# Second tile of an attention kernel: key blocks added on VectorE, row sums by four products, a new order of values, sums, projections and deltas

## The diff under test

The second tile's two blocks of probabilities are added on VectorE into key_sums (laid over q_stack, so the loads of the stack now also wait for the sums), and TensorE makes the row sums from it with four products in place of eight. The second tile's values come first, and its sums behind the projection of the first tile. The high deltas of the first tile then stand between the two projections. VectorE makes the high routed values (u_hi) before the second tile's inverse sums. The sum of chosen vectors goes to the free half of the bank of the keys. It holds for steps that have both A and F, seven of them; the first batch's attention keeps its way.

```diff
@@ -56,10 +56,10 @@
     u += [("A", "pv", 0), ("A", "pv", 1)] + [("A", "st", n) for n in range(8, 12)]
     u += [("-", "none", n) for n in range(4, 6)]
     u += [("N", "qkT", 0), ("N", "qkT", 1), ("N", "qkT", 2)]
-    u += [("A", "pv", 2), ("A", "pv", 3), ("F", "vsum", 0)]
+    u += [("A", "pv", 3), ("A", "pv", 2), ("A", "proj", 0)]
 
     u += [("-", "none", n) for n in range(6, 9)]
-    u += [("A", "proj", 0), ("A", "proj", 1), ("A", "yT", 0), ("A", "yT", 1)]
+    u += [("A", "proj", 1), ("-", "none", 9), ("A", "yT", 0), ("A", "yT", 1)]
     return u
 
 
@@ -208,6 +208,7 @@
                     for k in range(2))
 
         block_maxima = nc.alloc_sbuf_tensor_at("block_maxima", [P, TILES, GROUP, P], F32, offset=at_stack)
+        key_sums = nc.alloc_sbuf_tensor_at("key_sums", [P, KV, GROUP * P], F32, offset=at_stack)
         flat_stack = q_stack[:, :, :].rearrange("p h s -> p (h s)")
         shift = flat_stack[:, TILES * DIM:2 * TILES * DIM].rearrange("p (t n q) -> p t n q", t=TILES, n=GROUP)
         ones_r = flat_stack[:, 2 * TILES * DIM:2 * TILES * DIM + P]
@@ -215,6 +216,10 @@
         banks = [ctx.enter_context(nc.psum_tensor(f"bank{k}", [P, 512], F32)) for k in range(BANKS)]
         acc = [ctx.enter_context(nc.psum_tensor(f"acc{t}", [P, 512], F32)) for t in range(TILES)]
 
+        def chosen_bank():
+
+            return bank("qkT", 2)[:, SEQ:]
+
         def bank(kind, n, b=None):
 
             if isinstance(b, int) and (b, kind, n) in FIRST_BANK:
@@ -236,6 +241,8 @@
             yT_lo_ready=2, maxed=32, norms_taken=1, routed=1, row_stats=2, stat_step=8, q_step=6, q_normed=2, shift_ready=1, k_step=5, q_roped=2, k_roped=1, picked=4,
             vsum_ready=1, sums_taken=2, norm_step=4, quotient_ready=2, o_lo_ready=2, v_lo_ready=1, u_hi_ready=2, q_lo_ready=2, k_lo_ready=1,
             x1_ready=2, y_step=4, rms_ready=1, var_ready=2, y_ready=2, out_ready=2, route_step=5, sum_step=2,
+
+            key_summed=2,
 
             biased=1, masked=8, rooted=1, y_rooted=2, u_lo_ready=2)
         ONCE = ("const_loaded", "trig_loaded", "expand_loaded", "vectors_loaded", "gates_loaded", "w_hi_done",
@@ -284,7 +291,7 @@
                 "st": lambda n: ("exp_done", n + 1), "maskT": lambda n: ("chosenT_ready", 1),
                 "spread": lambda n: ("spread_ready", n + 1),
                 "pv": lambda n: (("sums_taken", "quotient_ready")[n % 2], n // 2 + 1),
-                "vsum": lambda n: ("v_lo_ready", 1), "qkT": lambda n: ("k_lo_ready", 1) if n == 2 else ("q_lo_ready", n + 1),
+                "qkT": lambda n: ("k_lo_ready", 1) if n == 2 else ("q_lo_ready", n + 1),
                 "proj": lambda n: ("x1_ready", n + 1)}
         AHEAD = {"A": 0, "F": -1, "N": 1}
 
@@ -404,6 +411,8 @@
                 if "N" in here:
                     wait(sp, "k_lo_ready", i + 1)
                     wait(sp, "q_lo_ready", i + 1)
+                    if "F" in here:
+                        wait(sp, "pv_done", i)
                     for g in range(KV):
                         stack_queries(sp, g)
                         stack_keys(sp, g, f"stacked{g}")
@@ -597,15 +606,22 @@
                                                start=True, stop=True)
                     ins.then_inc(S["spread_done"], 1)
 
-                def attend(u):
+                def attend(u, summed=False):
 
                     t, with_values = u // 2, u % 2
                     if u == 0:
                         wait(pe, "values_loaded", i)
-                    if not with_values:
+                    if u in (0, 3 if summed else 2):
                         wait(pe, "masked", i, 4 * (t + 1))
                         wait(pe, "exp_done", i, (4, 12)[t])
                     ps = take("pv", u)
+                    if summed and u == 2:
+                        wait(pe, "key_summed", f)
+                        for g in range(KV):
+                            ins = nc.tensor.matmul(ps[g * HD:(g + 1) * HD, :], ones[:, :], key_sums[:, g, :],
+                                                   start=True, stop=True, skip_group_check=True)
+                        ins.then_inc(S["pv_done"], 1)
+                        return
                     for kb in range(t + 1):
                         for g in range(KV):
                             pr = probs1[:, g, kb, :] if t else probs0[:, g, :]
@@ -618,17 +634,18 @@
 
                     if not A:
 
-                        ps = take("vsum", 0)
+                        wait(pe, "spread_ready", f, 3)
                         for j in range(ROUTES):
                             if j % 2 == 0:
                                 wait(pe, "picked", f, j // 2 + 1)
-                            ins = nc.tensor.matmul(ps[:, 0:SEQ], spread_sum, vecs[:, j, :], start=(j == 0),
+                            ins = nc.tensor.matmul(chosen_bank(), spread_sum, vecs[:, j, :], start=(j == 0),
                                                    stop=(j == ROUTES - 1))
                         ins.then_inc(S["vsum_done"], 1)
                         return
                     wait(pe, "vsum_ready", f)
-                    ps = take("vsum", 0)
-                    nc.tensor.matmul(ps[:, 0:SEQ], spread_sum, ssqT[:, :], start=True, stop=True
+                    if N:
+                        wait(pe, "k_hi_ready", n)
+                    nc.tensor.matmul(chosen_bank(), spread_sum, ssqT[:, :], start=True, stop=True
                                      ).then_inc(S["vsum_done"], 1)
 
                 def qk_transposed(u, n=n):
@@ -749,19 +766,19 @@
                 if F and A:
                     base(1, 11, 12)
                 if A:
-                    attend(2)
-                    attend(3)
+                    attend(3, True)
                 if F:
                     chosen_sum()
                     if not A:
                         base(1, 5, 12)
                 if A:
                     project(0)
-                    project(1)
+                    attend(2, True)
                 if F:
                     pe.wait_ge(S["w_b_low"], 4)
                     delta_high(0)
                     if A:
+                        project(1)
                         delta_high(1)
                         y_transposed(0)
                     delta_low(0)
@@ -918,7 +935,7 @@
                     quotient_hi(0)
                 if "F" in here:
                     wait(act, "vsum_done", f)
-                    nc.scalar.copy(v_hi[:, :], bank("vsum", 0)[:, 0:SEQ]).then_inc(S["v_hi_ready"], 1)
+                    nc.scalar.copy(v_hi[:, :], chosen_bank()).then_inc(S["v_hi_ready"], 1)
                 if "A" in here:
                     quotient_hi(1)
                     for t in range(TILES):
@@ -1105,10 +1122,10 @@
 
             sums = scratch[:, 0, :]
 
-            def inverse_sums(b, t):
-
-
-                wait(dve, "pv_done", b, 2 * t + 1)
+            def inverse_sums(b, t, summed=False):
+
+
+                wait(dve, "pv_done", b, 4 if summed and t else 2 * t + 1)
                 if t:
                     wait(dve, "quotient_ready", b, t)
                 dve.transpose(sums, bank("pv", 2 * t, b)[:, :]).then_inc(S["sums_taken"], 1)
@@ -1134,7 +1151,7 @@
 
             def v_low(f):
                 wait(dve, "v_hi_ready", f)
-                dve.tensor_tensor(v_lo[:, :], bank("vsum", 0)[:, 0:SEQ], v_hi[:, :].bitcast(F32), ALU.subtract
+                dve.tensor_tensor(v_lo[:, :], chosen_bank(), v_hi[:, :].bitcast(F32), ALU.subtract
                                   ).then_inc(S["v_lo_ready"], 1)
 
             def spread_v(k, to, of, ready):
@@ -1167,7 +1184,7 @@
                     wait(dve, "proj_done", b, t + 1)
                     if t == 0:
                         wait(dve, "res_loaded", b)
-                    dve.scalar_tensor_tensor(out=x_res[:, t, :], in0=bank("proj", t)[:, :], scalar=gates[:, 0:1],
+                    dve.scalar_tensor_tensor(out=x_res[:, t, :], in0=bank("proj", t, b)[:, :], scalar=gates[:, 0:1],
                                              in1=x_res[:, t, :], op0=ALU.mult, op1=ALU.add
                                              ).then_inc(S["x1_ready"], 1)
                     wait(dve, "x1_ready", b, t + 1)
@@ -1285,19 +1302,29 @@
                 if "A" in here:
                     inverse_sums(i, 0)
                     quotient(i, 0)
+                if "A" in here and "F" in here:
+                    settled_wait(dve, "masked", i)
+                    settled_wait(dve, "st_done", i)
+                    for k in range(2):
+                        gs = slice(2 * k, 2 * k + 2)
+                        settled_wait(dve, "exp_done", i, 2 * KV + 2 * k + 2)
+                        dve.tensor_tensor(key_sums[:, gs, :], probs1[:, gs, 0, :], probs1[:, gs, 1, :], ALU.add
+                                          ).then_inc(S["key_summed"], 1)
                 if "A" in here:
-                    inverse_sums(i, 1)
                     quotient_lo(i, 0)
-                    quotient(i, 1)
```

(10 more changed lines are left out.)

## What the kernel has to compute

```python
# attention, q = layernorm(x), k = v = ctx
q = _rms_norm(q, q_norm_w); k = _rms_norm(k, k_norm_w)
...
scores = jnp.einsum('bgnqd,bgkd->bgnqk', qg, k) * scale
scores = jnp.where(causal, scores, -1e+30)
attn = jax.nn.softmax(scores, axis=-1)
out = jnp.einsum('bgnqk,bgkd->bgnqd', attn, v)
...
x = x + jnp.tanh(g_xattn[0]) * (out @ w_out.T)
# adapters, on h = layernorm(x)
vecs = jnp.einsum('arh,bsh->bsar', A, h)
_, idx = jax.lax.top_k(jnp.linalg.norm(vecs, axis=-1), 4)
routes = jax.nn.one_hot(idx, 64).sum(-2) / 4
v = jnp.einsum('bsa,bsar->bsr', routes, vecs)
delta = jnp.einsum('bsa,ajr,bsr->bsj', routes, B, v)
x = x + jnp.tanh(g_ffn[0]) * (h @ W.T + bias + delta)
```

## Where the time went without the edit

| | |
|---|---|
| time, median of 3 | 470.68 us (469.63 to 471.29) |
| profiled execution | 469.97 us, span 468.2 us |
| granted TensorE clock, mean | 0.981 |
| PE busy | 428.2 us, 91% |
| DVE busy | 365.3 us, 78% |
| ACT busy | 166.9 us, 36% |
| POOL busy | 120.9 us, 26% |

### Its profile

One profiled execution on the slowest core, in us unless ns is written; L12 is line 12 of the kernel. 1 busy time (PEld: TensorE's weight loads), 2 busy tenths in 40 slices (PEclk: granted clock), 3 DMA queues, 4 the chain that ended last, 5 costly groups with the idle time before them and its releaser, 6 DMA issues.

```text
span 468.2 us, 8713 instructions
## 1 busy us (share of the span) xinstructions
PE 428.2 (91%) x2785; PEld 332.0 (71%) x2785; DVE 365.3 (78%) x1120; ACT 166.9 (36%) x306; POOL 120.9 (26%) x125
## 2 busy tenths in 40 slices
PE   0685767999999999999999999999999999899997
PEld 0551557748985789658984899668974898478875
DVE  5999869988888888788888889788868963785062
ACT  1594423460328013540337023621346012711320
POOL 1094059222024022402204122403222202411100
PEclk9998859999999999999999999999999999999999
DMA  6991953103521153104610152105310350101001
GB/s 216 408 296 47 190 125 104 59 1 72 143 68 45 25 133 111 57 0 100 169 58 0 42 136 91 57 0 123 103 46 1 79 133 17 45 2 45 1 0 46
DMA packets 23094, 39.76 MB, mean 85 GB/s; under 512 B 4160, under 2 KB 11424, under 8 KB 23072
## 3 DMA queue, kind: packets, MB, share of 16 engines
q1 hardware_dynamic: 20096, 29.36, 22.9%
q10 hardware_dynamic: 2176, 6.98, 3.8%
q0 software_dynamic: 800, 3.15, 3.5%
HBM read 21.40 MB, written 4.19 MB: 55 GB/s over the span
## 4 chain that ended last, share of the span: by engine, by line
PE 83%; DVE 7%; SPq 3%; DMA 2%; ACT 2%; issue 1%; POOL 0%; ACTq 0%; DVEq 0%
PE bank L447 28%; PE acc L447 28%; PE bank L613 8%; PE bank L470 5%; PE bank L580 4%; PE bank L642 2%; PE bank L544 2%; DMA x_out<-in_qw 2%; SPq L261 2%; PE bank L596 1%; SPq L266 1%; ACT probs L796 1%; PE bank L458 1%; DVE probs L1063 1%; PE bank L631 1%
## 5 line engine op out<-in xcount | busy, mean ns | idle before, releaser
L1063 DVE CUSTOM_DVE_ANT_0 probs<-bank,const 128x128 f32<-128x128 f32 (+1 forms) x248 | 73.7, 353 | 16.4 <-PE bank L470 15.0
L1367 POOL TENSOR_SCALAR_AFFINE_SELECT probs<-probs 128x512 f32<-128x512 f32 x64 | 46.7, 780 | 79.2 <-ACT probs L796 79.2
L796 ACT ACTIVATE probs<-bank 128x512 f32<-128x512 f32 x94 | 48.7, 612 | 27.8 <-PE bank L580 27.4
L1375 POOL TENSOR_TENSOR r_rms<-r_rms,minus_half 128x1 f32<-128x1 f32 x16 | 21.6, 1347 | 130.9 <-DVE r_rms L1178 130.9
L877 ACT ACTIVATE probs<-bank 128x512 f32<-128x512 f32 x32 | 19.1, 597 | 92.4 <-PE bank L447 92.4
L814 ACT CAST yT_hi<-bank 128x512 fp32r<-128x512 f32 x16 | 9.4, 587 | 95.1 <-PE bank L458 95.1
L447 PE MATMUL bank<-yT_hi,w_a_hi 128*128 128x256 f32 x256 | 41.5, 285 | 0.0
L447 PE MATMUL bank<-yT_hi,w_a_lo 128*128 128x256 f32 x256 | 41.5, 285 | 0.0
L447 PE MATMUL bank<-yT_lo,w_a_hi 128*128 128x256 f32 x256 | 41.4, 284 | 0.0
L470 PE MATMUL bank<-k_stack,q_stack 96*128 96x128 f32 (+1 forms) x224 | 31.6, 285 | 7.0 <-DMA k_stack<-k_lo 4.4
L447 PEld LDWEIGHTS bank<-yT_hi,w_a_hi 128*128 128x128 f32 x256 | 35.7, 192 | 0.1
(11 more groups left out here) (170 smaller groups left out, 867.0 us busy)
## 6 DMA issues: line engine op xcount, KB each, us to landing
q_stack<-q_hi SPq DMA_DIRECT2D x56, 128.0 KB, 2.3
x_next<-in_x SPq DMA_DIRECT2D x8, 512.0 KB, 4.0
x_res<-in_x SPq DMA_DIRECT2D x8, 512.0 KB, 3.5
out<-x_out SPq DMA_DIRECT2D x16, 256.0 KB, 2.1
q_stack<-q_lo SPq DMA_DIRECT2D x28, 128.0 KB, 2.3
w_a_in<-in_weights ACTq DMA_DIRECT2D x1, 2048.0 KB, 14.5
w_b_in<-in_weights ACTq DMA_DIRECT2D x1, 2048.0 KB, 28.1
w_a_lo<-in_weights POOLq DMA_DIRECT2D x1, 2048.0 KB, 15.1
```

The source lines that it names most:

```text
L796: nc.scalar.activation(to, bank("st", u, i)[:, :], ACT.Exp).then_inc(S["exp_done"], 1)
L1063: dve.tensor_tensor_reduce(slot, ps[:, k * SEQ:k * SEQ + keys], mask[:, 2 * P - keys:2 * P], 1.0, LOWEST, ALU.add, ALU.max, to).then_inc(S ...
L1367: pool.affine_select(out=block_, in_=block_, compare_op=ALU.is_ge, fill=0.0, base=0, pattern=[[0, GROUP], [1, P]], channel_multiplier=-1). ...
L1375: pool.tensor_tensor(r_rms[:, t:t + 1], r_rms[:, t:t + 1], minus_half[:, 0:1], ALU.pow).then_inc(S["y_rooted"], 1)
```

## Measured

New time over old: 1.0164, so slower.

| | before | after |
|---|---|---|
| time, median | 470.15 us of 4 runs (469.24 to 471.29) | 478.42 us of 4 runs (477.27 to 479.40) |
| ratio | | 1.0164, 95% interval 1.0141 to 1.0188 |
| span of the profiled execution | 468.2 us | 477.4 us |
| PE busy | 428.2 us | 427.3 us |
| DVE busy | 365.3 us | 381.6 us |

The change costs 8.3 us. VectorE is busy 16.3 us longer, about what its two additions in each of seven batches take, and TensorE only 0.9 us less. The chain of the earlier trace rows no longer holds only products: in the kernel after, it runs through GpSimd and VectorE ahead of the low deltas (start, duration, what, in order of time; short pieces between these rows are left out).

A forecast was written before the change was run, and what follows sets the result against it. The prediction took TensorE to bound the kernel where the change acts, with VectorE's added delay then making it wait. 470.7 us + 8.4 for six batches - 0.9 for the last attention batch = 478.2 us, range 472.0 to 483.5.

The forecast's parts named there:

- TensorE bounds this stretch: Where the change acts, TensorE's back-to-back products set the time; dropping half the second tile's row sums saves it 0.89 us.
- VectorE pays 2.4 us: Two 128x1024 additions per batch cost VectorE 2.4 us; only 0.91 us was idle, so it falls about 1.5 us behind.
- Room of 0.75 us for u_lo and 0.3 us for the second normalized tile: Slack in the steady stage before TensorE needs each: u_lo for low deltas, the second normalized tile for its transposes' weights.
- TensorE waits 1.6 us for u_lo and then briefly for the second tile: TensorE comes 0.89 us earlier, VectorE 1.5 us later; after these waits the batch ends 1.2 to 1.5 us later.
- The later transfers of the stack would be mostly hidden: Q_stack transfers start 1.5 us later, but the batch's same delay mostly hides that shift.
- Six batches at 1.4 us, 8.4 us: Six batches carry the full load, each ending 1.4 us later, adding 8.4 us.
- The last attention batch saves 0.9 us: There VectorE has no next batch to split and sat idle 2.47 us, so TensorE's saving stands: 0.9 us.
- The sum: Whole-kernel forecast: 470.7 us, plus 8.4 for six batches, less 0.9 for the last attention batch, gives 478.2 us.

## Review

### Why the prediction was right in the time, and where its reasons held only in part

The change makes the kernel 8.3 us slower, from 470.15 to 478.42 us (ratio 1.0164, 1.0141 to 1.0188). The main cause, worth 6.79 us over six batches in the profiled executions: VectorE, which prepares the low operands for TensorE, gets to them 1.42 us later in each batch, against a room of about 0.4 us, and TensorE stands still 1.23 us for u_lo in place of using what it saved. (VectorE's delay is measured from the second tile's first product to v_lo, the first of the low operands of the routed values: 8.71 us before, 10.13 us after.) The steady step, from one batch's first row sums to the next batch's in the middle of the kernel, grew from 51.51 to 52.53 us. A second cause is a new bank for one sum in the last step, 1.76 us. What makes VectorE late are two things that hide each other: its additions of 2.35 us, and the row sums that TensorE now makes only behind the first tile's projection. With only the additions put into the kernel before, it took 476.68 us (ratio 1.0115). With the additions cut to almost nothing in the changed kernel, and its row sums made from a table in their place, it took 479.36 us (1.0171), so nothing came back. With the row sums ahead of the projection again and the additions whole it took 477.26 us (1.0153), and with both edits 474.07 us (1.0067). That last run's end ran at a granted clock of 0.91, so the steady step is the better measure: 51.64 us, 0.13 us above before. That is not all of the way back: the kernel before with the same four products fewer has 50.64 us. The 1.00 us between them is the price of the rest of the new order, and of the 0.25 us that the cut additions still take, and no run divides it; in that run VectorE stood idle 0.75 us for the high half of v, ahead of u_hi, which now comes before the second tile's inverse sums.

Point by point:

- TensorE bounds this stretch, and half of the second tile's row sums, 0.89 us, goes. Right as a price: with the second key block left out of these sums, four products in the old order and no additions, the kernel took 463.19 us (0.9839), 0.87 us less per steady step. In the changed kernel the saving was smaller. From the second tile's first product to the transposes of the first normalized tile TensorE took 16.85 us before (305.15 to 322.00), 16.34 us after (310.98 to 327.32): 0.51 us saved. The four products behind the projection and the deltas behind them bring two more changes between kinds of products, and weight loading stands idle ahead of them 0.35 and 0.84 us in the timeline; that these changes ate the rest of the saving is argued, not shown.
- VectorE pays 2.4 us, 0.91 us of it out of idle time, and falls 1.5 us behind. The sizes were right: 2.35 us, and 1.42 us of delay. The reason was incomplete. The prediction treated the additions as the sole source of the delay; it never asked when TensorE would hand over the row sums in their new place. They end at 317.26, and the transposes that need them start at 317.34. With the additions cut, VectorE idled 0.78 us there and was as late as with them. That the delay came out at the size forecast from the additions alone is in part luck: VectorE's list was done at 317.20, only 0.06 us before the sums.
- Room of 0.75 us for u_lo and 0.3 us for the second normalized tile. The tighter one was the measure, and it was a little wider than 0.3: over five kernels the steady step grew by VectorE's added delay less 0.40 to 0.43 us. The prediction counted to the weights, 324.06. The transpose products started 0.53 us behind the second normalized tile before (324.29 against 323.76) and 0.11 us after (331.12 against 331.01), so 0.42 us of room were used up.
- TensorE waits 1.6 us for u_lo and then briefly for the second tile, and the batch ends 1.2 to 1.5 us later. The wait measured 1.66 us in weight loads, 1.23 us in products, and 0.23 us for the second tile. The net was over-sized: 1.02 us in the steady step, where the forecast used 1.4 us. The 1.4 has no working: a delay of 1.5 us less the tighter room of 0.3 us gives 1.2 us, and the measured pair, 1.42 less 0.42, gives 1.00 us.
- The later transfers of the stack would be mostly hidden. Mostly so. In the third and in the last of the eight batches ScalarE waited 1.62 and 2.6 us for them before it freed a bank (0.97 and 2.4 us before). In the third batch the scores of the third group then began late: 4.46 us behind the second group (126.37 to 130.83), where it was 3.81 us before.
- Six batches at 1.4 us, 8.4 us. The six steps took 6.79 us more (94.36 to 403.79 before, 95.50 to 411.72 after), 1.68 of them in the first. So this term was 1.6 us too large.
- The last attention batch saves 0.9 us. It saved 0.49 us (24.09 to 23.60 us from the first row sums to the last low deltas), about the 0.51 us that TensorE saves in a full batch.
- Missed altogether: the last step, which has no attention. The description of the change has it act in the seven steps that have both parts, but the new bank of the chosen vectors' sum holds for the last step too. There the sum goes to half a bank, whose other user is a mask that ScalarE has yet to read. TensorE waited 1.94 us there, and the stretch from the last low deltas to the end grew 1.76 us. With another bank in that step alone, the kernel took 475.91 us (1.0107), and the stretch had its old length, 40.36 us against 40.32.
- The sum. In the profiled executions: 1.14 us up to the first row sums, 6.79 in six steps, less 0.49 in the last attention batch, 1.76 in the last step, 9.2 us in all. The 1.14 us are not the change's: in the run with the other bank, whose start is the same code, the first row sums began at 93.86, ahead of the 94.36 of before. Without them 8.06 us are left, against 7.5 in the forecast: six batches over-sized by 1.61 us stood against a saving over-sized by 0.41 us and a step left out, 1.76 us. That the time came within 0.3 us of 478.42 is luck; that the kernel would be slower, by TensorE's wait for u_lo, is not.

### What to carry to other kernels

When work moves from the bounding engine to a helper, count two arrival times for the helper's next operation: the end of its own list, and the moment the first engine hands it its operand in the new order. Only the later one counts, and taking away the other brings nothing; to tell them apart, remove each alone and both together. And read every bank or buffer that a change reassigns also in the first and last steps, where its neighbours in time are others.

### What the runs showed of the hardware

The start of the kernel is not the same in every execution although the code is. The granted clock over 70 to 90 us was 0.91 in the profiles of after and of the additions alone, and 1.00 in before and in all other runs:

```profile
70.00:90.00 20.00, 17.20 (x125) 15.47 (x124) 17.98 (x63) 5.82 (x12) 10.95 (x5) 0.91 0.26 72
```

```profile
70.00:90.00 20.00, 18.52 (x143) 16.47 (x141) 17.99 (x72) 7.30 (x15) 10.59 (x6) 1.00 0.34 94
```

(A stretch; its length; busy us and records of PE, PEld, DVE, ACT, POOL; granted clock; DMA share; GB/s. The first is after, the second the kernel after with the other bank.) The first row sums began at 95.50 and 93.86. The difference, over 1 us, belongs to the single execution and not to the kernel. By the chain of waits 24 product records of one line took 2.86 us in before (from 77.36) and 4.36 us in after (from 77.24), part of them at the lower level, 1.2 GHz in place of 2.4: the granted clock over 77.2 to 81.6 us was 1.00 in before and 0.61 in after. The Trainium skill, "TensorE: Matmul & The Clock Gate", in "What's actually happening", calls the throttled state the default that activity releases; the traces agree so far that the clock was 0.82 and 0.75 (before and after) over 60 to 82 us, where TensorE was busy 15.6 and 15.5 of 22 us, and 1.00 over 82 to 125 us, where it was busy 42.8 and 41.6 of 43 us.

An addition of two float32 tiles of 128x1024 took 1.212 to 1.221 us over 14 of them, the same as the row of vecs from which it was priced. The Trainium skill, "VectorE: DVE Perf Modes", in its section on the TRN2 errata, gives (N + 151) / 0.96 ns for such an addition, an estimate of 1.224 us, and the trace agrees.
